# State-space stack: TensorE spreads B of a turn's first two states, ScalarE applies the norm's weight and shift, the gate product stands between two feeds

## The edit

- TensorE makes the first two states' rows of B itself: one column of the identity, repeated to 128 columns, times the projected rows in SBUF, into both halves of `head` (`spread_b`, two matmuls in each turn, between `add_up(u, 4)` and `add_up(u, 5)`). `feed(u, 0, 0)` reads them there, and takes delta * u from the copy in SBUF. The DMA of B's first quarter brings two states, not four.
- The norm of turns 2 to 7 was two VectorE operations; it is now one on VectorE (times 1/std) and one on ScalarE (`shift`: times weight plus shift).
- `make_sz` stands between the two feeds of the first quarter, not ahead of them. ScalarE copies delta * u ahead of the turn's first decays, not behind the feeds, and takes the logarithm for z's gate ahead of the softplus.
- `center(u + 1)` waits for `feed(u, 0, 0)`, the last reader of `head`, and not for the copy of delta.

```diff
--- before.py
+++ after.py
@@ -819,6 +820,9 @@
                     if q:
                         sp.wait_ge(pool_fed.sem, pool_fed.at((u - 1, q)))
                 b = u % 2
+                if q == 0:
+                    sp.dma_start(b_ring[:, 0, 2:4], C.rows[f"m3{u // 2}"][b, 2:4, :].unsqueeze(0).to_broadcast([P, 2, S])).then_inc(b_in[0], 16)
+                    return
                 sp.dma_start(b_ring[:, q], C.rows[f"m3{u // 2}"][b, 4 * q:4 * q + 4, :].unsqueeze(0).to_broadcast([P, 4, S]))\
                     .then_inc(b_in[q], 16)
 
@@ -849,7 +853,7 @@
             def center(n):
                 b = n % 2
                 if n in (1, *AFTER[:1]) or 1 < n < 8:
-                    pe.wait_ge(delta_copied.sem, delta_copied.at(n - 1))
+                    pe.wait_ge(fed.sem, fed.at((n - 1, 0, 0)))
                 if n < 2:
                     ins = mm(head[:, 0], C.center[:], x[:, seq(b)], start=True, stop=True)
                 elif n in LAST:
@@ -879,7 +883,10 @@
 
             def convolve(u):
                 b, l = u % 2, u // 2
-                pe.wait_ge(normed.sem, normed.at(u))
+                if u in TURNS[:2]:
+                    pe.wait_ge(normed.sem, normed.at(u))
+                else:
+                    pe.wait_ge(shifted.sem, shifted.at(u))
                 pe.wait_ge(tapped.sem, tapped.at(l))
                 for h in range(H):
                     for k in range(K):
@@ -903,6 +910,12 @@
                 for h in range(H):
                     ins = mm(head[:, h], dt_w[u // 2][:, h, :], x_low[0:LOW + 1, u % 2, :], start=True, stop=True)
                 ins.then_inc(dt_made.sem, dt_made.step(u))
+
+            def spread_b(u):
+                pe.wait_ge(delta_copied.sem, delta_copied.at(u))
+                for s in range(2):
+                    ins = mm(head[:, s], C.ident[0:LOW, s:s + 1].to_broadcast([LOW, P]), x_low[0:LOW, u % 2, :], start=True, stop=True)
+                ins.then_inc(spread.sem, spread.step(u))
 
             def begin_y(u):
                 pe.wait_ge(sz_made.sem, sz_made.at(u))
@@ -923,6 +936,7 @@
             project_z(0)
             project_x(0)
             project_dt(0)
+            spread_b(0)
             for u in TURNS:
                 more = u + 1 in TURNS
                 center(u + 1)
@@ -944,8 +958,12 @@
                 if more:
                     project_x(u + 1)
                     project_dt(u + 1)
-                for j in (3, 4, 5, 6):
-                    add_up(u, j)
+                add_up(u, 3)
+                add_up(u, 4)
+                if more:
+                    spread_b(u + 1)
+                add_up(u, 5)
+                add_up(u, 6)
             center(AFTER[1])
             add_up(TURNS[-1], 7)
             add_out(AFTER[1])
@@ -968,6 +986,12 @@
                 activation(rstd[:, n % 2, :], y_ps[n % 2][:, 0], ACT.Ln, bias=C.eps[:]).then_inc(var_logged.sem, var_logged.step(n))
                 act.wait_ge(var_logged.sem, var_logged.at(n))
                 activation(rstd[:, n % 2, :], rstd[:, n % 2, :], ACT.Exp, scale=-0.5).then_inc(rooted.sem, rooted.step(n))
+
+            def shift(n):
+                b, l = n % 2, n // 2 - 1
+                act.wait_ge(scaled.sem, scaled.at(n))
+                activation(z[:, seq(b)], head[:, 0], ACT.Identity, scale=ln[:, 0, l:l + 1], bias=ln[:, 1, l:l + 1])\
+                    .then_inc(shifted.sem, shifted.step(n))
 
             def sigmoid_u(u):
                 act.wait_ge(convolved.sem, convolved.at(u))
@@ -1010,8 +1034,7 @@
                 activation(delta[:, u % 2], head, ACT.Copy).then_inc(delta_copied.sem, delta_copied.step(u))
 
             def copy_du(u):
-
-                act.wait_ge(fed.sem, fed.at((u, 0, 1)))
+                act.wait_ge(du_made.sem, du_made.at(u))
                 activation(du[:, u % 2], du_ps, ACT.Copy).then_inc(du_copied.sem, du_copied.step(u))
 
             def skips(u):
@@ -1044,17 +1067,19 @@
             log_z(0)
             softplus(0)
             copy_delta(0)
+            copy_du(0)
             act.wait_ge(prepared.sem, prepared.at("decay"))
             decays(0, 0)
             sigmoid_z(0)
             skips(0)
             for u in TURNS:
                 more = u + 1 in TURNS
-                copy_du(u)
                 decays(u, 1)
                 decays(u, 2)
                 square(u + 1)
                 root(u + 1)
+                if u + 1 in TURNS[2:]:
+                    shift(u + 1)
                 decays(u, 3)
                 decays(u, 4)
                 if more:
@@ -1068,11 +1093,12 @@
                 decays(u, 6)
                 if more:
                     copy_low(u + 1)
+                    log_z(u + 1)
                     softplus(u + 1)
                 decays(u, 7)
                 if more:
-                    log_z(u + 1)
                     copy_delta(u + 1)
+                    copy_du(u + 1)
                     decays(u + 1, 0)
                     sigmoid_z(u + 1)
                     skips(u + 1)
@@ -1102,18 +1128,20 @@
                     .then_inc(scanned.sem, scanned.step((u, j)))
 
             def feed(u, q, s):
-                dve.wait_ge(b_in[q], 16 * (u + 1))
-                if q:
-                    dve.wait_ge(du_copied.sem, du_copied.at(u))
+                dve.wait_ge(du_copied.sem, du_copied.at(u))
+                if (q, s) == (0, 0):
+                    dve.wait_ge(spread.sem, spread.at(u))
+                    rows, by = head.rearrange("p (o s) t -> p o s t", o=1), du[:, u % 2]
                 else:
-                    dve.wait_ge(du_made.sem, du_made.at(u))
+                    dve.wait_ge(b_in[q], 16 * (u + 1))
+                    rows, by = b_ring[:, q:q + 1, 2 * s:2 * s + 2, :], du_ps
                 if q >= 2:
                     dve.wait_ge(scanned.sem, scanned.at((u, 2 * q - 3)))
                 elif u:
                     dve.wait_ge(scanned.sem, scanned.at((u - 1, 2 * q + 5)))
                 v.tensor_tensor(inp[:, q % 2, :, 2 * s:2 * s + 2, :],
-                                b_ring[:, q:q + 1, 2 * s:2 * s + 2, :].to_broadcast([P, H, 2, S]),
-                                du_ps.rearrange("p h (o t) -> p h o t", o=1).to_broadcast([P, H, 2, S]), ALU.mult)\
+                                rows.to_broadcast([P, H, 2, S]),
+                                by.rearrange("p h (o t) -> p h o t", o=1).to_broadcast([P, H, 2, S]), ALU.mult)\
                     .then_inc(fed.sem, fed.step((u, q, s)))
 
             def close(u):
@@ -1125,16 +1153,15 @@
                 dve.wait_ge(rooted.sem, rooted.at(n))
                 if n < 2 or n in LAST:
                     v.tensor_tensor(z[:, seq(b)], head[:, 0], rstd[:, b, :], ALU.mult).then_inc(normed.sem, normed.step(n))
+                elif n not in AFTER:
+                    v.tensor_tensor(head[:, 0], head[:, 0], rstd[:, b, :], ALU.mult).then_inc(scaled.sem, scaled.step(n))
                 else:
                     l = n // 2 - 1
                     v.scalar_tensor_tensor(head[:, 0], head[:, 0], ln[:, 0, l:l + 1], rstd[:, b, :], ALU.mult, ALU.mult)\
                         .then_inc(scaled.sem, scaled.step(n))
                     dve.wait_ge(scaled.sem, scaled.at(n))
-                    if n in AFTER:
-                        ins = v.scalar_tensor_tensor(x[:, seq(b)], head[:, 0], ln[:, 1, l:l + 1], x[:, seq(b)], ALU.add, ALU.add)
-                    else:
-                        ins = v.tensor_scalar(z[:, seq(b)], head[:, 0], ln[:, 1, l:l + 1], None, ALU.add)
-                    ins.then_inc(normed.sem, normed.step(n))
+                    v.scalar_tensor_tensor(x[:, seq(b)], head[:, 0], ln[:, 1, l:l + 1], x[:, seq(b)], ALU.add, ALU.add)\
+                        .then_inc(normed.sem, normed.step(n))
 
             def make_u(u):
                 dve.wait_ge(u_sig.sem, u_sig.at(u))
@@ -1177,8 +1204,8 @@
             prepared_by(ins, "center")
             make_u(0)
             make_du(0)
+            feed(0, 0, 0)
             make_sz(0)
-            feed(0, 0, 0)
             feed(0, 0, 1)
             for u in TURNS:
                 more = u + 1 in TURNS
@@ -1203,8 +1230,8 @@
                     make_du(u + 1)
                 scan(u, 7)
                 if more:
+                    feed(u + 1, 0, 0)
                     make_sz(u + 1)
-                    feed(u + 1, 0, 0)
                     feed(u + 1, 0, 1)
             close(TURNS[-1])
             scale(AFTER[1])
```

More of the change, by code:

```diff
@@ L790, in mamba_stack @@
         centered, varied = marks("centered", NORMS), marks("varied", NORMS)
-        convolved, z_made, x_made, dt_made = (marks(k, TURNS) for k in ("convolved", "z_made", "x_made", "dt_made"))
+        convolved, z_made, x_made, dt_made, spread = (marks(k, TURNS) for k in ("convolved", "z_made", "x_made", "dt_made", "spread"))
         y_summed = marks("y_summed", steps)
@@ L798, in mamba_stack @@
         decayed, rated = marks("decayed", steps), sem("m3_rated")
```

(3 more changed lines are left out.)

## The computation

```python
def _mamba(x, in_w, cw, cb, xpw, dtw, dtb, A_log, Dp, ow):
    xz = x @ in_w
    u, z = jnp.split(xz, 2, axis=-1)
    ...
    u = jax.nn.silu(uc)                      # uc: u convolved over time, 4 taps
    proj = u @ xpw
    dt = proj[..., :DT_RANK]
    Bm = proj[..., DT_RANK:DT_RANK + D_STATE]        # 16 states
    Cm = proj[..., DT_RANK + D_STATE:]
    delta = jax.nn.softplus(dt @ dtw + dtb)
    A = -jnp.exp(A_log)
    def step(h, inp):
        d_t, b_t, c_t, u_t = inp
        dA = jnp.exp(d_t[..., None] * A)
        h = dA * h + (d_t * u_t)[..., None] * b_t[:, None, :]
        y = jnp.einsum('bdn,bn->bd', h, c_t)
        return (h, y)
    ...
    y = jnp.moveaxis(ys, 0, 1) + u * Dp
    y = y * jax.nn.silu(z)
    return y @ ow
for i in range(4):
    y = _mamba(x, ...)
    x = _layer_norm(y + x, ln_w[i], ln_b[i])
```

## Where the time went without the edit

| | us |
|---|---|
| median of 3 runs | 759.7 (759.08 to 760.37) |
| the profiled execution, its time | 757.07 |
| its span, slowest core (1) | 755.2 |
| spans of the eight cores | 746.0 to 755.2 |
| busy, whole span: PE / DVE / ACT / POOL | 542.8 / 536.7 / 393.6 / 369.2 |

### Its profile

One profiled execution on the slowest core, in us unless ns is written; L12 is line 12 of the kernel. 1 busy time (PEld: TensorE's weight loads), 2 busy tenths in 40 slices (PEclk: granted clock), 3 DMA queues, 4 the chain that ended last, 5 costly groups with the idle time before them and its releaser, 6 DMA issues. The chain is left out here.

```text
span 755.2 us, 8600 instructions; the slowest of 8 cores (746.0 to 755.2 us)
## 1 busy us (share of the span) xinstructions
PE 542.8 (72%) x2609; PEld 369.4 (49%) x2609; DVE 536.7 (71%) x847; ACT 393.6 (52%) x999; POOL 369.2 (49%) x217
## 2 busy tenths in 40 slices
PE   4018006798739478985688888898897788889886
PEld 2017004445526137763456666566665433664474
DVE  3898863255573975655889999899899457637653
ACT  4540003446516525324687687687786168538743
POOL 0557000134402550004779889789798557307620
PEclk9999556879976699997699999999998989999999
DMA  3798000000000500001451641642633000000000
GB/s 64 221 307 272 4 1 0 1 1 2 1 1 16 195 0 1 1 0 35 191 189 51 210 155 72 223 125 100 226 101 125 0 0 1 1 1 0 1 1 15
DMA packets 24396, 54.97 MB, mean 73 GB/s; under 512 B 8704, under 2 KB 11550, under 8 KB 23838
## 3 DMA queue, kind: packets, MB, share of 16 engines
q1 hardware_dynamic: 23342, 54.26, 22.3%
q10 hardware_dynamic: 1008, 0.17, 0.1%
HBM read 53.78 MB, written 0.56 MB: 72 GB/s over the span
## 5 line engine op out<-in xcount | busy, mean ns | idle before, releaser
L1237 POOL TENSOR_TENSOR m_hs<-m_hs,m_c_ring 128x1024 f32<-128x1024 f32 x64 | 149.9, 2363 | 11.8 <-DVE m_hs L1101 11.8
L1101 DVE TENSOR_TENSOR_SCAN m_hs<-m_bank,m_inp 128x1024 f32<-128x1024 f32 x64 | 144.4, 2277 | 1.2 <-PE m_bank L917 0.9
L917 PE MATMUL m_bank<-m_hs,w_c_ident 128*128 128x256 f32 x512 | 129.7, 405 | 8.4 <-POOL m_hs L1237 8.3
L917 PEld LDWEIGHTS m_bank<-m_hs,w_c_ident 128*128 128x128 f32 x512 | 99.4, 201 | 37.2 <-POOL m_hs L1237 21.7
L1032 ACT ACTIVATE m_bank<-m_delta,m_decay 128x255 f32<-128x255 f32 x256 | 106.1, 461 | 16.8 <-DVE m_hs L1101 15.9
L1229 POOL TENSOR_TENSOR m_inp<-m_b_ring,m_du 128x1024 f32<-128x1024 f32 x24 | 56.7, 2361 | 31.4 <-ACT m_du L1015 15.8
L1114 DVE TENSOR_TENSOR m_inp<-m_b_ring,m_bank 128x1024 f32<-128x1024 f32 x40 | 47.6, 1207 | 0.9 <-DMA m_b_ring<-m_rows 0.9
L1814 POOL TENSOR_TENSOR a_prob<-a_prob,a_rden 128x512 f32<-128x512 f32 (+1 forms) x16 | 23.5, 1466 | 41.6 <-DVE a_rden L2090 41.6
L2439 PE MATMUL p_gbank<-p_prod,w_c_ident 128*128 128x128 f32 x112 | 14.7, 294 | 38.9 <-POOL p_prod L2408 38.9
L2019 ACT ACTIVATE a_prob<-a_bank,a_nmax 128x128 f32<-128x128 f32 (+1 forms) x64 | 26.1, 419 | 26.7 <-DVE a_nmax L2086 26.7
L2649 ACT ACTIVATE p_ht<-p_tps 32x512 f32<-32x512 f32 x1 | 0.6, 587 | 67.5 <-PE p_tps L2655 67.5
(11 more groups left out here) (427 smaller groups left out, 1358.5 us busy)
## 6 DMA issues: line engine op xcount, KB each, us to landing
m_c_ring<-m_rows SPq DMA_DIRECT2D x36, 512.0 KB, 9.2
m_b_ring<-m_rows SPq DMA_DIRECT2D x35, 512.0 KB, 8.2
w_m_tap_rows<-in_m_tap_rows SPq DMA_DIRECT2D x4, 512.0 KB
w_m_in_w<-in_m_in_w SPq DMA_DIRECT2D x5, 256.0 KB
w_c_pos<-in_c_pos SPq DMA_DIRECT2D x1, 1024.0 KB
w_moe_gate<-in_moe_gate SPq DMA_DIRECT2D x1, 1024.0 KB
w_moe_up<-in_moe_up SPq DMA_DIRECT2D x1, 1024.0 KB
w_moe_down<-in_moe_down SPq DMA_DIRECT2D x1, 1024.0 KB
```

What stands on the lines that cost most here:

```text
L917: ins = mm(y_ps[u % 2][:, h], C.ident[:], hs[:, q % 2, h, s, :], start=False, stop=j == STEPS[-1] and s == 3)
L1101: v.tensor_tensor_scan(flat(hs[:, q % 2, h]), flat(dA[h]), flat(inp[:, q % 2, h]), 0.0, ALU.mult, ALU.add)\
L1237: nc.gpsimd.tensor_tensor(hs[:, q % 2, h], hs[:, q % 2, h], c_ring[:, q], ALU.mult)\
```

## Timing with the edit

New time over old: 0.9858, so faster.

The changed kernel took 749.74 us (median of six; before 758.69, median of six). The ratio is 0.9858, 95% interval 0.9811 to 0.9905, so it is faster, by some 10.8 us (7 to 14). Some executions have all cores of a die slower; the ratio leaves them out. The forecast was 753.7 us, between 750.3 and 757.8: right in direction, short in size, and 0.6 us too high at its lower end.

A forecast was written before the change was run, and what follows sets the result against it. VectorE was taken to bound the stack. At most 10.4 us leave its path and 4.2 us come back in seven turns, so 6 us stay: 753.7 us expected, between 750.3 and 757.8.

The forecast's parts named there:

- VectorE sets the turn: In the stack VectorE bounds: busy 27.33 us in a stretch of 29 us, POOL 25.86, PE 24.71.
- What leaves VectorE's path: Norm work (2.9 and 0.5 us), the gate product's sigmoid wait (6.1) and a DMA wait (0.9): 10.4 us at most.
- The feed with PSUM and SBUF exchanged: The feed reading PSUM and SBUF in exchanged roles should take as long as before; a feed was 1.21 us.
- What comes back: In seven turns of the stack, gating behind the spread and norm and softplus chains take back 4.2 us.
- a gating of y that waits for TensorE's sums: The spread pushes the sums of steps 5 to 7 about 1 us later; gating waits 0.3 us a turn.
- the norm and softplus chains: Gating to next norm, and softplus, have almost no slack against the shorter VectorE path: 0.3 us a turn.
- The 0.9 us wait for the DMA: VectorE's wait for B's DMA in the first turn, 0.9 us, goes.
- The strongest rival: PE, at 24.71 us plus 1.1 a turn, sets the turn: about 762 us; no own chance given, slower 0.08.

## Afterwards

### Why the prediction was short of the gain

The main cause of the gain is the place of one VectorE operation. In each turn (one sequence through one layer, eight in the stack) VectorE multiplies z by its sigmoid, the gate product. Before, it stood ahead of both feeds of the next turn and waited for that sigmoid at every turn's end. With the product moved between the two feeds and nothing else touched, turns went from 28.49 us (on the two cores where TensorE kept its clock) or 29.1 (on the six others) to 27.59 us where B's rows were in time, and the kernel gained 5 us. With all its parts the turn is 27.42 us and the gain on the same chip 9.3.

- **VectorE sets the turn: right.** It is busy 29.6 of 30 us in the changed kernel. The product put back ahead of the feeds cost 0.75 us a turn, the norm's weight and shift put back on VectorE 0.58 us.
- **What leaves VectorE's path: right in size.** Forecast were 6.1 us of waits for the sigmoid and 3.4 us of norm work. The wait is 0.0 in the changed kernel, and its order is worth 0.75 us a turn. From the norm's first operation to the start of the next scan VectorE took 0.92 us before and 0.34 after, 0.58 us a turn, 3.5 in six. The feed with PSUM and SBUF exchanged takes 1202 ns against 1208, as assumed.
- **What comes back: over-sized; this is the step that failed.** The forecast took back 4.2 us in seven turns: 0.3 us a turn for a gating of y that waits for TensorE's sums behind the spread (TensorE's two matmuls that make B's rows), and 0.3 for the norm and softplus chains. The second came as sized: 0.29 us a turn in the turn's last scan, for decays that ScalarE writes behind the softplus. The first, 2.1 us in all, didn't come: the gating has no wait. So an undisturbed turn shrank by 0.75 + 0.58 - 0.29 = 1.04 us; 28.49 to 27.42 us is 1.07.
- **Why the gating didn't wait.** Times here count from the start of the product of delta and u, in undisturbed turns. TensorE's last sum ends at 8.32 us, 7.45 before: 0.9 us later, and about 1 was forecast. The gating starts at 8.36 us, 8.87 before: 0.5 us earlier, and 0.9 was forecast. The last scan ahead of it, held up by the decays, starts at 0.99 us and not at 0.61. So the sum is done just in time, 0.04 us ahead, where it was 1.4 us ahead before. With weight and shift back on VectorE the last scan starts at 0.61 us and doesn't wait, and the gating waits 0.26 us and starts at 8.36 again. The forecast added two waits of which the first takes up the second. This is read from the traces; no run took the decays' wait away alone.
- **TensorE's clock: missing from the sum.** On six of eight cores before, the slowest among them, the granted clock fell from 1.00 to 0.50 (2.4 to 1.2 GHz) for 3 to 4 us, mostly in every other turn. The five turns from the third on took 145.3 us on such a core and 142.5 on one that kept its clock, 2.9 us more, in later norm, softplus and sigmoid. Up to the first of these falls both cores did the same at the same times, so the fall is what set them apart. In the changed kernel these falls are gone on all eight cores; its same turns take 137.1 us. The trace of the kernel before showed 0.94 in some stretches of 29 us beside 1.00 in others, and waits of 1.4 and 1.8 us for the norm and the softplus; they were taken as given. The 2.9 us, and the return that was over-sized by 2.2 (4.2 against 7 x 0.29), make 5.1 us; 4.8 lay between the forecast gain of 6.0 and the measured 10.8, whose interval is wide.
- **What removed the falls: in part open.** Before, TensorE paused 1.3 to 1.5 us in most turns for a gating that came late; with the change it doesn't pause there but for single 0.3 to 0.8 us. The spread isn't needed for it: without it no clock falls between the first turn and the last, and with the order alone it falls only behind pauses of 2.7 to 2.8 us. But the pause by itself doesn't decide: before, core 2 kept 1.00 behind the same 1.30 us pause behind which core 0 fell, no fall followed the pauses of 1.49 us ahead of the last turn, and with the spread added to the kernel before and nothing else, two pauses of 2.1 and 2.3 us had none. What decides there was not tried. The Trainium skill, "TensorE: Matmul & The Clock Gate", section "What's actually happening", says that the gate has just two ratios and follows how busy the array has lately been. The rows at 1.00 and 0.50 agree with the two ratios; on the second, two cores with the same work up to the fall went different ways.
- **What the spread is for.** The forecast priced only its cost. In an undisturbed turn it gives nothing: without it a turn takes 27.39 us. But then the first feed hangs on B's rows, and in the fifth turn the DMA made it wait 2.2 to 2.8 us on three of eight cores, both without the spread and with the order alone; the slowest core sets the time. In the changed kernel such waits are single ones of 0.3 to 0.8 us. The 4.3 us between the order alone (5) and the whole change (9.3) are no pure measure of the spread, as the whole change is also 0.17 us a turn shorter, and its smaller DMA for B was not tried apart from it. The 0.9 us wait for the DMA was placed in the first turn; it stood in the fifth, at 478 us.
- **The strongest rival,** TensorE setting the turn, didn't happen at full clock: its busy share rose from 26.5 to 27.6 of 30 us, though behind the spread it is level with VectorE at the gating. It did happen with the spread added to the kernel before, on two cores whose clock was 0.81: turns of 31.3 us, in which TensorE was busy 30.1 us.

### What to carry to other kernels

An operation that waits for another engine at the head of a group should stand behind the first one that is ready; here two swapped lines were worth more than the moved work. Two waits forecast one behind the other on the same engine should not be added: the first delays what would run into the second. A shorter path of the bottleneck engine can also shorten the pauses of TensorE, so compare the turns of cores whose granted clock stays at 1.00 with those of cores where it falls before summing: the difference is a term of its own. Added work that hides a late transfer earns its cost on the worst core, not in the typical turn.

### What was not expected of the hardware

- Within one execution of one kernel, the cores settle into different patterns: falls of the clock at 422, 480 and 538 us on core 0 and none on core 2 between the first turn and the last, with turns of 29.07 and 28.49 us, though both did the same up to the first fall.
- With the spread added to the kernel before and nothing else, cores 0 and 1 ran at a granted clock of 0.81 for 78 us of the stack, while cores 2 and 3 of the same die had no 0.81 there: they were at 1.00 but for two falls to 0.50 of 3.4 us each. The Trainium skill, "TensorE: Matmul & The Clock Gate", section "Seeing it yourself", gives 13/16 for a peak-current limiter that takes a whole die; the 0.81 agrees with that ratio, the extent doesn't: here, in the stack, it held two of the die's four cores.
- Where the first feed hangs on them, B's rows, spread over the partitions by DMA, made it wait 2.2 to 2.8 us in the fifth turn on three of eight cores, and 1.2 us or less in all others behind the first. Both kernels that read them so show it in that same turn, on cores 1, 4 and 7 of one and 0, 2 and 7 of the other. Why that turn was not found.
